# A graph layer on one core: edge tiles of 120 rows in place of 125, ids turned on the chip

## The diff under test

A tile has R = 120 edges: TIL = 834 tiles, of which the last is short, CT = 53 to a chunk (39 in the last), NB = 14 groups. The ids that the kernel is handed lie in columns of 125 (`srcT`), or flat (`dst`). So at the start they are turned. dst is loaded flat in rows of 120, cast to float, transposed by TensorE, and copied by ACT with the sign turned to `negdst`. `srcT` is loaded, cast, transposed to rows of 125, copied by ACT, written to DRAM flat, read back in rows of 120, transposed again, and cast by DVE into `src_i`. `elr_all` moves out of `negdst` to other memory, er gets memory of its own (`er_kept`), the tables grow, and the scratch slots move with them. All that counts tiles, rows or columns of edges follows.

```diff
+R = 120
+TIL = -(-E // R)
+CT = -(-TIL // NCH)
...
+            eng.dma_start(id_col.bitcast(INT32), srcT).then_inc(S["ids_loaded"], 16)
+            load_x(0)
+            eng.wait_ge(S["ids_made"], 1)
+            eng.dma_start(id_dst[:, 0:TG, :].bitcast(INT32), spread_rows(dst, R)).then_inc(S["ids_loaded"], 16)
...
-                eng.dma_start(dst_i[:, :], dstT).then_inc(S["heads_in"], 16)
...
-            eng.dma_start(src_i[:, :], srcT).then_inc(S["idx_loaded"], 16)
+            eng.wait_ge(S["ids_made"], 7)
...
-                    for c in range(NCH):
+                    for c in range(NCH if g < LAST else NCH - 1):
...
-            for u in range(ET // 2):
+            for u in range(TIL // 2):
...
+            act.wait_ge(S["ids_turned"], 1)
+            fn(id_row[:, 0:4, :], ps[:, 0, 0:4 * P].rearrange("p (k n) -> p k n", n=P), ACT.Copy).then_inc(S["ids_kept"], 1)
...
+            act.dma_start(src_flat[0:TG * 128 * P].rearrange("(k q r) -> q k r", q=128, r=P), id_row[:, 0:TG, :]).then_inc(S["src_moved"], 16)
...
+            fn(negdst[:, 0:512], ps[0:R, 2, :], ACT.Copy, scale=-1.0).then_inc(S["ids_kept"], 1)
...
+            act.wait_ge(S["src_moved"], 32)
+            act.dma_start(id_src[:, 0:TG, :], src_flat[0:TG * 128 * R].rearrange("(k q r) -> q k r", q=128, r=R)).then_inc(S["src_moved"], 16)
...
+            v.wait_ge(S["ids_loaded"], 80)
+            v.tensor_copy(id_col, id_col.bitcast(INT32)).then_inc(S["ids_made"], 1)
+            v.tensor_copy(id_dst, id_dst.bitcast(INT32)).then_inc(S["ids_made"], 1)
             first_tile()
+            v.wait_ge(S["ids_turned"], 4)
+            v.tensor_copy(src_i[:, 0:512], ps[0:R, 0, :]).then_inc(S["ids_made"], 1)
+            v.tensor_copy(src_i[:, 512:TIL], ps[0:R, 1, 0:TIL - 512]).then_inc(S["ids_made"], 1)
             stats(0, 0, 0)
...
-            v.tensor_scalar(negdst[:, :], dst_i[:, :], -1.0, None, ALU.mult).then_inc(S["negdst_ready"], 1)
```

More of the change, by code:

```diff
@@ L22 @@
 NCH = 16
-CL = E // NCH
-CT = CL // P
+R = 120
+TIL = -(-E // R)
+CT = -(-TIL // NCH)
+LT = NCH * CT
+LAST = TIL - (NCH - 1) * CT
+CL = CT * R
+EP = NCH * CL
+LW = LT * 8
+assert TIL % 2 == 0 and 0 < LAST <= CT
+TG = TIL // 128
+TREM = TIL - 128 * TG
 X = 8
@@ L31 @@
 RING = 32
-FIRST = 11
+FIRST = 12
 AROWS = 4
@@ L65, in block_tiles @@
 def block_tiles(k):
-    return NCH * (min(TB * k + TB, CT) - TB * k)
+    return sum(NCH if g < LAST else NCH - 1 for g in range(TB * k, min(TB * k + TB, CT)))
 def logits_by(k):
@@ L181, in gps_layer @@
         rcnt_ = rcnt[:, :]
[L182 to L186, removed]
+        EWLO = R2W - LW
+        EW = R2[0:R, EWLO:R2W].rearrange("p (t h) -> p t h", h=H)
+        EW2 = R2[0:R, EWLO:R2W].rearrange("p (u h) -> p u h", h=2 * H)
+        WS = [R2[:, LW + 2048 * i:LW + 2048 + 2048 * i].rearrange("p (k n) -> p k n", k=KC) for i in range(4)]
         w_vg, w_k, w_v, w_q = WS
@@ L519, in _ @@
             eng.sem_inc(S["consts_ready"], 1)
-            for t_ in (ident[:, :], halves[:, :], half2[:, :], before[:, :], EW2[:, ET // 2, :]):
+            for t_ in (ident[:, :], halves[:, :], half2[:, :], before[:, :]):
                 st.done(eng.memset(t_, 0.0))
@@ L606, in _ @@
                     report(u - BEHIND)
-            for u in range(ET // 2 - BEHIND, ET // 2):
+            for u in range(TIL // 2 - BEHIND, TIL // 2):
                 report(u)
@@ L640, in mm, with turn_ids @@
                 return pe.matmul(o, l, r, start=start, stop=stop)
-            pe.wait_ge(S["node_ready"], 1)
-            pe.wait_ge(S["tops_below"], 1)
+            def turn_ids(out_rows, tab, n, b):
+                for k in range(TG + 1):
+                    w_ = min(128, n - 128 * k)
+                    o_ = ps[0:out_rows, b + k // 4, (k % 4) * 128:(k % 4) * 128 + w_]
+                    last = pe.transpose(o_, tab[0:w_, k, :], ident[0:w_, 0:w_])
+                return last
+            pe.wait_ge(S["consts_ready"], 2)
+            pe.wait_ge(S["ids_made"], 3)
+            for k in range(TG + 1):
+                w_ = min(128, ET - 128 * k)
+                last = pe.transpose(ps[0:w_, k // 4, (k % 4) * P:(k % 4) * P + P], id_col[:, 128 * k:128 * k + w_], ident[0:P, 0:P])
+            last.then_inc(S["ids_turned"], 1)
+            pe.wait_ge(S["ids_made"], 4)
+            turn_ids(R, id_dst, LT, 2).then_inc(S["ids_turned"], 1)
+            pe.wait_ge(S["tables_ready"], 1)
+            pe.wait_ge(S["ids_made"], 5)
             for c in range(TC):
@@ L814, in turn_block @@
                 for g in range(TB * k, min(TB * k + TB, CT)):
[L815 to L816 removed]
+                    last = pe.transpose(ps[:, b, (g % TB) * R:(g % TB) * R + R], tab_[:, g - first, :, :].rearrange("p c h -> p (c h)"),
+                                        ident[0:R, 0:R])
                 last.then_inc(S["seg_t_psum"], 1)
```

169 lines of the change are left out of this document (99 added, 70 removed).

## What the kernel has to compute

```
xn = layernorm(x)                                   # x: 6250 nodes x 512
el, er = sums of (xn@W_src+b)*attn_l, (xn@W_dst+b)*attn_r   # 8 heads
e  = leaky(el[src] + er[dst]);  a = softmax of e over the edges of one dst
gnn = segment_sum((xn@W_val+b)[src] * a, dst)       # 100000 edges, sorted by dst
mix = linear attention of xn with feature maps (Wq, Wk, Wv, omega), @ Wo
x  = x + gnn + mix
x  = x + expert layer(layernorm(x))                 # sinkhorn, top-k, 8 experts
```

## Baseline

| | |
|---|---|
| span of the profiled execution | 3182.6 us (its record has no other time) |
| median of three runs | 3184.9 us |
| busy: PE, POOL, DVE, ACT | 2569.4, 2209.5, 1621.1, 993.6 us |
| mean granted TensorE clock | 0.907 of full speed |
| indirect DMAs of 125 rows | 800 (L552), 800 (L594), 50 (L537), 50 (L565) |
| indirect DMAs of 112 rows | 56 (L618), 56 (L627) |

### Profiler output for the unedited kernel

One profiled execution on the slowest core, in us unless ns is written; L12 is line 12 of the kernel. 1 busy time (PEld: TensorE's weight loads), 2 busy tenths in 40 slices (PEclk: granted clock), 3 DMA queues, 4 the chain that ended last, 5 costly groups with the idle time before them and its releaser, 6 DMA issues.

```text
span 3182.6 us, 47522 instructions
## 1 busy us (share of the span) xinstructions
PE 2569.4 (81%) x10463; PEld 1790.9 (56%) x10464; DVE 1621.1 (51%) x2963; ACT 993.6 (31%) x2564; POOL 2209.5 (69%) x1847
## 2 busy tenths in 40 slices
PE   6689999999999989951676777777888988934998
PEld 3366677776677744420454556665666766723443
DVE  6612222222222269985854555555666666767232
ACT  2312222222222210020454444554555655600111
POOL 6287778777778777877877877777777777600454
PEclk9889999999999989985699998898988999955999
DMA  4341121111111133420566667777777777630111
GB/s 144 122 105 33 31 37 29 29 29 29 30 31 29 23 105 119 117 64 3 157 174 173 176 181 183 185 186 182 194 193 187 196 193 195 175 111 0 45 52 38
DMA packets 276032, 341.23 MB, mean 107 GB/s; under 512 B 164855, under 2 KB 184030, under 8 KB 275850
## 3 DMA queue, kind: packets, MB, share of 16 engines
q0 software_dynamic: 218672, 227.51, 31.6%
q1 hardware_dynamic: 51709, 93.57, 9.1%
q10 hardware_dynamic: 5594, 19.52, 1.7%
HBM read 285.65 MB, written 55.25 MB: 107 GB/s over the span
## 4 chain that ended last, share of the span: by engine, by line
POOL 41%; PE 19%; issue 16%; DMA 13%; DVE 8%; DVEq 2%; POOLq 0%; ACT 0%; ACTq 0%
POOL R L552 31%; PE ps L640 17%; DMA R<-val_tab,src_i 11%; POOL R L594 8%; POOL er_starts L565 2%; DMA work<-in_x_dram 1%; DVEq L239 1%; DVE R L1463 1%; DVE work L1557 1%; DMA R<-in_L_gnn_b_dst_dram 1%; PE ps L934 1%; DVEq L1463 1%; PE ps L664 1%; DVE R L1444 0%; DVE R L1500 0%
## 5 line engine op out<-in xcount | busy, mean ns | idle before, releaser
L640 PE MATMUL ps<-R,work 125*125 (+3 forms) x5240 | 1650.6, 470 | 225.7 <-DVE R L1463 207.2
L640 PEld LDWEIGHTS ps<-R,work 125*125 125x125 f32 (+2 forms) x5240 | 987.6, 195 | 795.0 <-issue 655.7
L552 POOL DMA_INDIRECT R<-el_tab,src_i x800 | 984.6, 1231 | 341.1 <-issue 288.7
L594 POOL DMA_INDIRECT R<-val_tab,src_i x800 | 978.7, 1223 | 280.7 <-issue 180.8
L1463 DVE TENSOR_TENSOR R<-R,ps (+1 forms) x800 | 521.2, 693 | 131.4 <-DVE ps L1452 125.6
L1113 ACT ACTIVATE work<-work 125x125 f32<-125x125 f32 x900 | 277.8, 309 | 500.0 <-PE ps L640 472.1
L640 PE MATMUL ps<-work,R 128*128 128x250 f32 x1600 | 359.5, 383 | 21.8 <-DMA work<-R 21.8
L1110 ACT ACTIVATE work<-work,negdst 125x125 f32<-125x125 f32 x900 | 353.6, 393 | 59.2 <-issue 34.5
L640 PEld LDWEIGHTS ps<-work,R 128*128 128x128 f32 x1600 | 308.9, 194 | 59.1 <-issue 21.8
L1452 DVE COPY ps<-R (+1 forms) x401 | 69.9, 175 | 299.2 <-POOLq L600 227.1
L1295 DVE TENSOR_TENSOR R<-ps,R 125x512 f32<-125x512 f32 x50 | 34.6, 692 | 358.1 <-PE ps L640 358.1
(11 more groups left out here) (256 smaller groups left out, 2186.0 us busy)
## 6 DMA issues: line engine op xcount, KB each, us to landing
work<-in_x_dram SPq DMA_DIRECT2D x33, 500.0 KB
R<-el_tab,src_i POOLq DMA_INDIRECT x800
R<-val_tab,src_i POOLq DMA_INDIRECT x800, 5.9
val_tab<-R SPq DMA_DIRECT2D x50, 253.9 KB
work<-R SPq DMA_DIRECT2D x25, 500.0 KB
work<-xm_tab SPq DMA_DIRECT2D x50, 250.0 KB
out_dram<-R SPq DMA_DIRECT2D x50, 250.0 KB
xm_tab<-work ACTq DMA_DIRECT2D x17, 500.0 KB
```

What stands on the lines that cost most here:

```text
L552: eng.indirect_dma_start(out=ELP[:, g, c, :], out_offset=None, in_=el_tab[:, :], in_offset=bass.IndirectOffsetOnAxis(ap=src_i[:, t:t + 1], ...
L594: eng.indirect_dma_start(out=ring[:, slot, :], out_offset=None, in_=val_tab[:, :], in_offset=bass.IndirectOffsetOnAxis(ap=src_i[:, 2 * u + ...
L640: return pe.matmul(o, l, r, start=start, stop=stop)
```

## Timing with the edit

Run time went down by 3.5%.

The changed kernel takes 3068.7 us, the median of four runs (3060.72 to 3077.32), against 3181.93 for the kernel before (four runs, 3174.07 to 3187.08). The ratio is 0.9649, with a 95% interval of 0.9626 to 0.9673. The forecast was 3080 us. Between the medians the gain is 113 us, between the spans 107.

The account below looks back on a forecast made before the run. GpSimd's gathers were taken to pace the first tile stage, share the second with TensorE, and delay the logits' end by 37.5 us. 3182.6 + 16 - 33 - 85 = 3081, rounded to 3080 us; own range 3040 to 3130, with neighbouring cases 2985 to 3200.

Parts of the forecast that it names:

- A gather of 120 rows, 1.00 us: Both GpSimd gather groups: a 120-row gather takes 1.00 us against 1.20 for 125 rows, bounds 0.86 and 1.20.
- The rival in which only 16 engines are cheap: GpSimd gathers: only row counts split over 16 engines are cheap; put an untimed 112-row kernel at 3080 to 3110 us.
- Start, +16: Ahead of the first x tile: loading and turning the ids delays TensorE's first x transposes by 16 us, bounds 0 and +40.
- Logits, -33: End of the logits: DVE's 37.5 us wait before the last el block goes, less 4.5 us of longer DVE passes.
- Tiles, -85: The tile stages, 1560 to 2800 us: cheaper val gathers save 85 us over three stages, bounds -28 and -155.
- First stage: Tiles from 1560 to 2200 us, paced by GpSimd: 434 gathers take 573 us, taken as 580 for 640, -60.
- Second: Tiles from 2200 to 2600 us: GpSimd's 348 us and TensorE's 353 overlap partly, 375 for 400, -25.
- the third: Tiles from 2600 to 2800 us: TensorE's work grows by 7 us, earlier landings give as much back, 0.
- No cheaper gather: Both GpSimd chains: 1.20 us for any row count that is not 16 times something, 3290 us, slower; 17%.
- Better still: Tiles: the gather falls below 1 us and TensorE stays fed at 96%, -155 there, 3000 us; 12%.
- That of a bound TensorE (3138): Tiles: TensorE bounds all three stages, at most 86% busy, -28 in place of -85, 3138 us; 20%.
- The landing of a val gather, 2 to 3 us: Sign on val gathers: landing 2 to 3 us after issue if rows spread over 15 engines, near 5.9 if not.

Follow-up runs that it names:

- bench_rows: Kernel holding only GpSimd's indirect gathers and their loads, for 22 row counts from 16 to 128; 120 rows took 983 ns, 125 rows 1204, 128 rows 951.
- pad128: The kernel before, with its 800 tiles of 125 rows, but el and val gathers of 128 rows, three of them unread: 2987.96 us, ratio 0.9389.
- lag5: The changed kernel with GpSimd's report of a landed pair of val gathers 5 pairs behind the issue, not 3: 3051.96 us, ratio 0.9593.

## Afterwards

### Why the prediction was right, by its steps

- **A gather of 120 rows, 1.00 us.** Right: 0.98. The argument, that 125 is dear by its split and not by its count, is shown by bench_rows, and by pad128 within the kernel. The rival in which only 16 engines are cheap falls with 120 and 105 rows, 0.04 and 0.02 us over the line of the counts with 16. The moving cursor that the Trainium skill describes (DMA: Bandwidth & Descriptors, section Why a DMA increments its semaphore by 16 and not by 1), if it costs anything on GpSimd, costs no more than that in bench_rows. The closeness of 1.00 to 0.98 is in part luck: I took the experts' 112-row gather, 993 ns, and added 11, while in bench_rows a 112-row gather takes 936 ns and the 120-row one 47 more. Why the experts' gathers are 57 ns dearer than the bench's stays open.
- **Start, +16.** Measured +18.0 at the first el gather, +19.8 at the first x transposes. The ids were in at 20.9 and not at 14; the two trips from the issue of the write to TensorE's turn took 20.1 us (24.36 to 44.43) for 18.
- **Logits, -33.** Measured -35.5 between the first el gather and the first tile. Only the wait of 37.5 us could go, and it went. GpSimd's chain was shorter than I said, 1173 us for 1240. 21 of these 67 us are the gathers (838.4 for 834 x 1.03 = 859), 46 the gaps (254.0 for 834 x 0.36 = 300). I had carried over 0.36 us of "issue" per gather; 0.30 is the gap, and the rest were the 12 pauses, 49 us in all, which came with 125 rows and with no el gather of 120 or 128. This error cost nothing, as VectorE was next either way.
- **Tiles, -85.** Measured -90.5. First stage: the 493 gathers from 1540 to 2200 are 1.339 us each, so 434 take 581 us; I said 580. Second: 400/291 = 1.375 us, 264 take 363; I said 375. That makes -59 and -37, and leaves +5 for the third, where I said 0. TensorE's share in the first stage is 86%, where I said near 88%. The second term was mis-sized through TensorE's own work, which I scaled up by tiles from 1.34 us a tile. Over the same edges (2152.8 to 2555.0 us before, 2075.7 to 2440.5 after) TensorE is busy 338.2 us for 253 tiles before and 325.5 for 263 after, 1.34 and 1.24 us each, at a granted clock of 0.89 and 0.93. The work a tile fell by 7% and the clock rose by 4%, which I had left out of the count; what made the rest isn't shown.
- **The rivals.** No cheaper gather fell with 0.98 us. Better still had its gather below 1 us, but TensorE fed to 96% did not come, it was 86% and 90%. That of a bound TensorE (3138) had its mechanism half right: TensorE took over. Its price was wrong: 86% is no ceiling, as the second stage shows with 90%.
- **The landing of a val gather, 2 to 3 us.** Wrong: 4.1. The step that failed is the carrying over of the 2.2 us of the experts' gathers; bench_rows gives 3.7 for one alone. In the third term I had earlier landings give back the 7 us that TensorE grows by; about 5 were not given back, and that the dearer landing is why is argued and not shown. That landings were still being waited for shows in lag5, where a longer lag took 17 us off.

Start, logits and tiles sum to +18.0 - 35.5 - 90.5 = -108.0, and the spans differ by 107.3. The forecast was 102 from the same span (16 - 33 - 85). The mechanism held at each step; that the sum came within 6 us is helped by errors of +2 and -2.5 in the first two terms, and of -12 and +5 in the second and third of the tiles, which partly cancel.

### What to carry to other kernels

Before an indirect DMA is called expensive, factor its row count: here, from 112 to 128 rows, counts that divide by 16, 15, 14 or 13 cost GpSimd 0.94 to 0.99 us, 125 rows 1.20, 127 rows 2.55, and a few unused rows more may be the cheapest repair: in this kernel three of them gained 195 us, the new tile shape of 120 rows 113. And an engine that has dropped off the chain can still set the pace through the one between: try a longer lag for its reports (five pairs for three took 13 to 17 us off two of these kernels, and less surely 8 to 11 off a third), and look at the waits again after each gain.

### What the hardware showed that was not expected

- More rows took less time: 128 rows 0.951 us, 127 rows 2.553, 126 rows 0.990, of 2080 bytes each, and the same 1.20 us for 125 rows whether they have 32 or 2080 bytes.
- GpSimd pauses of several us that nothing in the profile accounts for came with 125, 115, 122 and 127 rows (6.9, 7.5, 11.3 and 16.2 us of "issue" before eight gathers, 2.1 without a pause), and not with 124, 114 or 119; each of these rests on one series of eight. In the kernels 125-row el gathers had 12 and 13 pauses, and those of 120 and 128 rows none. What GpSimd waits for there isn't shown.
- A DMA's landing depends on the split as its issue does: alone, 3.2 us at k = 16 (112 rows), 5.5 at 5, 8.7 at 2, 15.1 at 1.
